# Sending each finished tile of an expert unit on its own in a mixture-of-experts kernel

## The chip, the cores and the metric

The kernel runs on one core of a Trainium2 chip. The core has five engines that run side by side, each with its own instruction stream: TensorE (PE, with its weight loads shown as PEld), VectorE (DVE), ScalarE (ACT), GpSimd (POOL) and SyncE (SP). They wait for each other through semaphores. The metric is the device time of one execution in microseconds; three timed runs and one profiled execution of the kernel before are known.

## The reference

There are 2 sequences of 1024 tokens with 256 values each. First a feed-forward layer whose last 64 outputs come from weights chosen per sequence (in the kernel: the "cond" stage). Then a router gives each token two of eight experts, and each expert is a two-layer network of width 1024. The two expert results are scaled by the router's gates and added to the input:

```python
h   = gelu(x @ fc1_w.T + fc1_b)
u   = concat([h @ fc2_w.T + fc2_b, h @ experts_w[itok].T + experts_b[itok]])   # 256 values
S   = sigmoid(u @ Wg);  G, I = top_k(S, 2)                                   # 2 of 8 experts
y_e = gelu_tanh(u @ W1[e] + b1[e]) @ W2[e] + b2[e]
out = x + sum over the two chosen e of G_e * y_e
```

## The kernel before, in words

Matrix products in 32-bit floats are made of three products of split numbers: ScalarE writes the high part of an operand (`hT`, `w1s`, `w2s`, `xT`), VectorE the low part. The kernel has two stages.

In the cond stage the 2048 tokens pass in 8 blocks of 256. GpSimd scatters the routed rows by expert into a table in device memory (`expert_rows`). The output tensor is filled with the input `x` meanwhile.

In the expert stage the rows of each expert are worked in units of 256 rows, that is 2 tiles of 128; the last unit of an expert (one that "closes" it) may have a third tile, and its adds always go out as 3 tiles. In the profiled execution there are 16 units before the last one, and 39 adds belong to them (2 for each, and a third for each of the 7 that close an expert). A word per unit (`Units`) tells every engine the expert, the number of tiles, and whether the unit closes its expert.

For each unit, TensorE runs the first layer in 8 pieces (L634, into `hps`) and, three pieces behind, the second layer (L642, into `yps`). ScalarE applies gelu (L871) and makes the high part of the hidden values (L874). VectorE makes their low part (`lo_h`, L932), which TensorE needs for the second layer.

The results of unit i-1 are finished by VectorE between the pieces of unit i, in `expert_y`: at c = 2 it takes them out of `yps` and adds the second bias (L1147, into `ysum`, a part of `rows`). At c = 3 it waits until all adds of the unit before have landed (`y_added`), and scales tile 0 by its gates (`gated`, L1152, into `ysb`). At c = 4 it scales tile 1 and, in a closing unit, tile 2, and then copies the unit's row numbers from `meta` into `yidx` (L1177). That copy raises `y_ready` once for the unit. The instructions of one engine run in the order in which they are written, so the low part of hidden piece c = 4 stands between `gated` of tile 0 and `gated` of tile 1.

GpSimd does nothing else in this stage than the adds. `add_unit` waits for `y_ready` and then issues an indirect DMA for each tile (L428): it adds the 128 rows of `ysb[:, j]` onto the rows of `out` that `yidx` names, and raises `y_added` by 16 when it has landed. Its wait goes through `hold`, which waits for a semaphore and raises another one.

The last unit has a path of its own. TensorE finishes its tiles one after another, VectorE scales them in place in `ysum` (L1255, L1257) and raises `last_ready` for each. GpSimd waits until every add of the units before has landed (`hold(y_added, ...)`, L440), because a row of the last unit may be the same output row as one that is still being added, and then issues the last three adds (L443), with a `hold` on `last_ready` before each. It ends by waiting for them.

Of the kernel before, what the change touches and what calls it, by code (L numbers as in the profile page):

```python
# [23 lines left out]
ALU = mybir.AluOpType  # L24
# [4 lines left out]
J = UNIT // P  # L29
WIDE = UNIT + P  # L30
JW = WIDE // P
# [4 lines left out]
def adaln_ffn(nc, x, itok, fc1_w, fc1_b, fc2_w, fc2_b, exp_w, exp_b, wg, w1, b1, w2, b2, out):  # L36
# [6 lines left out]
    E = wg.shape[1]  # L43
# [28 lines left out]
    with ExitStack() as ctx:  # L72
        def sb(name, shape, dt):
            return ctx.enter_context(nc.sbuf_tensor(name, shape, dt))

        def sem(name):
            return ctx.enter_context(nc.semaphore(name))
# [27 lines left out]
        meta = sb("meta", [P, MAXU + 2, JW, E + 1], F32)  # L105
        yidx = sb("yidx", [P, JW], I32)
# [95 lines left out]
        captured, y_ready, y_added = sem("captured"), sem("y_ready"), sem("y_added")  # L202
# [15 lines left out]
        def wait_past(eng, semaphore, n):  # L218

            if not isinstance(n, int) or n > 0:  # L220
                eng.wait_ge(semaphore, n)

        def unit_count(eng):
            return eng.value_load(first_i[0:1, E:E + 1], min_val=E, max_val=MAXU)

        class Units:
# [19 lines left out]
            tiles = property(lambda self: self.field(T_AT, 4))  # L246
# [119 lines left out]
        @block.gpsimd  # L366
        def _(pool):
            nc.gpsimd.memset(ones[:, :], 1.0).then_inc(const_ready, 1)
            nc.gpsimd.memset(ident[:, :], 0.0).then_inc(zeroed, 1)
            nc.gpsimd.memset(before[:, :], 1.0).then_inc(zeroed, 1)  # L370
            nc.gpsimd.memset(earlier[:, :, :], 1.0).then_inc(zeroed, 1)
            pool.wait_ge(zeroed, 3)
            nc.gpsimd.affine_select(out=ident[:, :], in_=ident[:, :], compare_op=ALU.not_equal, fill=1.0, base=0,
                                    pattern=[[-1, P]], channel_multiplier=1).then_inc(ident_ready, 1)

            nc.gpsimd.affine_select(out=before[:, :], in_=before[:, :], compare_op=ALU.is_gt, fill=0.0, base=0,
                                    pattern=[[1, P]], channel_multiplier=-1).then_inc(const_ready, 1)

            nc.gpsimd.affine_select(out=earlier[:, :, :], in_=earlier[:, :, :], compare_op=ALU.is_gt, fill=0.0,
                                    base=0, pattern=[[1, E], [-1, E]], channel_multiplier=0).then_inc(const_ready, 1)  # L380
            nc.gpsimd.iota(lane_i, [[P, JW]], base=0, channel_multiplier=1).then_inc(const_ready, 1)
            nc.gpsimd.iota(thr_i, [[UNIT, MAXT - 1]], base=WIDE, channel_multiplier=0).then_inc(const_ready, 1)
            nc.gpsimd.iota(base_i, [[R, E]], base=0, channel_multiplier=0).then_inc(const_ready, 1)
            nc.gpsimd.iota(unit_i, [[1, MAXU + 1]], base=0, channel_multiplier=0).then_inc(const_ready, 1)
            nc.gpsimd.iota(row_i, [[UNIT, MAXU + 1]], base=0, channel_multiplier=0).then_inc(const_ready, 1)
            nc.gpsimd.memset(fill[:, :, :], 0.0).then_inc(fill_ready, 1)

            def hold(semaphore, n):

                pool.wait_ge(semaphore, n)  # L390
                pool.sem_inc(pool_held, 1)

            def split_first(m):
                hi, lo = ((w1s[:, h].rearrange("p k f -> p (k f)") for h in range(2)) if m == 0 else
                          (w2s[:, 0, h].rearrange("p c d -> p (c d)") for h in range(2)))
                hold(raw_landed[m], 16)
                for n in range(PIECES):
                    part = slice(n * KD * F // PIECES, (n + 1) * KD * F // PIECES)
                    nc.gpsimd.tensor_scalar(hi[:, part], wraw[m][:, 0, part], 1.0, 0.0, ALU.mult, ALU.add
                                            ).then_inc(w_hi[m], 1)  # L400
                for n in range(PIECES):
                    part = slice(n * KD * F // PIECES, (n + 1) * KD * F // PIECES)
                    hold(w_hi[m], n + 1)
                    done = nc.gpsimd.tensor_tensor(lo[:, part], wraw[m][:, 0, part], hi[:, part].bitcast(F32),
                                                   ALU.subtract)
                done.then_inc(w_ready[m], 2 - m)

            split_first(0)
            split_first(1)

            def scatter(v, q):
                hold(slots_done, v + 1)
                for k in range(2):
                    for j in range(J):
                        pool.indirect_dma_start(xs[:, :], bass.IndirectOffsetOnAxis(ap=idx[q][:, k, j:j + 1], axis=0),  # L415
                                                xrow[q][:, j, :], None).then_inc(scattered[q], 16)

            with pool.Fori(0, NV, 2) as v:
                for q in range(2):
                    scatter(v + q, q)  # L420

            pool.wait_ge(table_ready, 1)
            pool.wait_ge(out_set, 32)

            def add_unit(i, tiles=J):
                hold(y_ready, i + 1)
                for j in range(tiles):
                    pool.indirect_dma_start(out[:, :], bass.IndirectOffsetOnAxis(ap=yidx[:, j:j + 1], axis=0),  # L428
                                            ysb[:, j, :], None, compute_op=ALU.add).then_inc(y_added, 16)

            units_of = Units(pool, "pool_word")
            with pool.Fori(0, unit_count(pool) - 1) as i:
                closed = units_of.take().closes
                with pool.If(closed > 0):
                    add_unit(i, JW)
                with pool.Else():
                    add_unit(i)
                units_of.fetch(i + 1)

            hold(y_added, pool.value_load(last_i[0:1, E - 1:E], min_val=E - 1, max_val=MAXU - 1) * (16 * J) + 16 * (E - 1))  # L440
            for j in range(JW):
                hold(last_ready, j + 1)
                pool.indirect_dma_start(out[:, :], bass.IndirectOffsetOnAxis(ap=last_idx[:, j:j + 1], axis=0),  # L443
                                        ysum[:, j, :], None, compute_op=ALU.add).then_inc(y_added, 16)
            pool.wait_ge(y_added, unit_count(pool) * (16 * J) + 16 * E)
# [465 lines left out]
        def _(dve):  # L911
# [234 lines left out]
            def evac(i, e, lo, hi):  # L1146
                nc.vector.tensor_tensor(ysum[:, lo:hi, :], yps[:, lo:hi, 0:D],  # L1147
                                        b2bc[:, bass.ds(e, 1), :].broadcast_to([P, hi - lo, D]), ALU.add
                                        ).then_inc(y_evac, 1)

            def gated(i, e, j):
                nc.vector.tensor_scalar(ysb[:, j, :], ysum[:, j, :], meta[:, bass.ds(i, 1), j, bass.ds(e, 1)],  # L1152
                                        None, ALU.mult)

            def expert_y(i, e, closed, c):


                if c == 2:
                    dve.wait_ge(y0_done, i + 1)
                    evac(i, e, 0, 1)  # L1160
                    with dve.If(closed > 0):
                        dve.wait_ge(s2_done, C * NV + C + C * i)
                        evac(i, e, 1, JW)
                    with dve.Else():
                        dve.wait_ge(s2_done, C * NV + C + C * i)
                        evac(i, e, 1, J)
                if c == 3:
                    dve.wait_ge(y_evac, NV + 2 + i * 2)
                    wait_past(dve, y_added, 16 * J * i + 16 * e)
                    gated(i, e, 0)  # L1170
                if c == 4:
                    gated(i, e, 1)
                    with dve.If(closed > 0):
                        gated(i, e, 2)
                    with dve.Else():
                        dve.nop()
                    nc.vector.tensor_copy(yidx[:, :].unsqueeze(1), meta[:, bass.ds(i, 1), :, E]).then_inc(y_ready, 1)  # L1177

            def lo_x_part(v, parity, k):
                if k == 0:  # L1180
# [64 lines left out]
            units_of = Units(dve, "dve_word")  # L1245
            expert_unit(0, 0, units_of.take())
            with dve.Fori(1, units) as i:
                this = units_of.take()
                expert_unit(i, this.expert, this, (this.expert_before, this.opens))

            i = units - 1
# [32 lines left out]
```

## Time and profile before

| what | value |
|---|---|
| three timed runs | 407.52, 409.36 and 409.83 us (median 409.36) |
| profiled execution, its own time | 407.79 us |
| its span, first to last instruction | 406.1 us |
| TensorE busy in the span | 364.2 us (90%) |
| VectorE, ScalarE, GpSimd busy | 227.6, 243.9, 119.6 us |
| mean granted TensorE clock | 0.963 of full speed |

The span is the time from the first to the last instruction; the execution's own time is 1.7 us more. "Busy" counts the time in which an engine works on data. An engine that is idle often is not a loss: the question is always which engine the others wait for in a stretch, and at the end of the kernel which chain of work ends last. The adds issued by GpSimd are shown twice in the trace: once as the engine's own work on the DMA (1.55 us in the usual case), and once as the DMA's time from issue to landing.

### The profile page before, as it was taken

What the parts mean: (1) busy time and instruction counts of PE and PEld (TensorE: products, weight loads), DVE (VectorE), ACT (ScalarE), POOL (GpSimd) and SP (SyncE); (2) the same over time, 40 slices, a digit from 0 to 9 for tenths busy, and PEclk for the clock granted to TensorE, in tenths of its full rate; (3) what the DMA queues carried; (4) which work ended last, traced back from release to release, by engine and by line L of the source; (5) the groups of instructions that cost most, each with busy time, mean ns of one, the idle gap of its engine ahead of it and who ended that gap; (6) DMA issues with size and microseconds to landing.
All of it is one profiled execution on the core that took longest, in us unless ns stands there. A gap on an engine that the chain in (4) does not pass through costs nothing.

```text
span 406.1 us, 11420 instructions
## 1 busy us (share of the span) xinstructions
PE 364.2 (90%) x2995; PEld 357.4 (88%) x2996; DVE 227.6 (56%) x630; ACT 243.9 (60%) x524; POOL 119.6 (29%) x108
## 2 busy tenths in 40 slices
PE   7899899999987786499999699999999999999950
PEld 6899899999987785499999699999999999999940
DVE  3444855565657455346677755557645544666530
ACT  4745556656631075467789776788776667687500
POOL 2250742223335100041131542113433113305251
PEclk9989989999998999599999999999999999999995
DMA  7964114121112585832648673236632232303042
GB/s 234 416 272 129 30 55 157 55 77 54 55 55 98 171 240 176 290 67 52 169 118 239 153 191 64 55 53 179 145 66 53 53 58 34 66 0 39 1 53 26
DMA packets 33353, 45.66 MB, mean 112 GB/s; under 512 B 2762, under 2 KB 29714, under 8 KB 33170
## 3 DMA queue, kind: packets, MB, share of 16 engines
q1 hardware_dynamic: 25072, 35.28, 26.8%
q0 software_dynamic: 7584, 9.85, 15.0%
q10 hardware_dynamic: 674, 0.24, 0.4%
q8 instruction: 12, 0.20, 0.2%
q14 instruction: 11, 0.09, 0.1%
HBM read 31.87 MB, written 15.59 MB: 117 GB/s over the span
## 4 chain that ended last, share of the span: by engine, by line
PE 75%; DMA 7%; issue 5%; SPq 3%; DVE 3%; ACT 2%; POOL 1%; ACTq 1%; POOLq 0%; DVEq 0%
PE hps L634 23%; PE yps L642 22%; PE yps L471 12%; PE hps L460 10%; PE xps L480 3%; DMA raw<-in_L_ffn_W 3%; DMA cbias<-in_L_cond_experts_b 2%; PE yps L585 1%; PE hps L585 1%; ACT g L871 1%; DMA expert_rows<-fill 1%; PE rL L526 1%; DMA out_rows<-ysb,yidx 1%; POOL out_rows L443 1%; SPq L323 1%
## 5 line engine op out<-in xcount | busy, mean ns | idle before, releaser
L932 DVE TENSOR_TENSOR hT<-g,hT 128x256 fp32r<-128x256 f32 (+1 forms) x200 | 91.4, 460 | 103.3 <-ACT hT L874 67.9
L634 PE MATMUL hps<-xT,w1s 128*128 (+1 forms) x816 | 134.8, 301 | 15.5 <-issue 7.7
L634 PEld LDWEIGHTS hps<-xT,w1s 128*128 128x128 f32 x816 | 115.4, 190 | 18.7 <-issue 17.0
L642 PE MATMUL yps<-w2s,hT 128*128 (+1 forms) x888 | 128.3, 283 | 0.5 <-DVE hT L932 0.5
L428 POOL DMA_INDIRECT out_rows<-ysb,yidx x39 | 64.7, 1658 | 189.6 <-DVE yidx L1177 182.6
L642 PEld LDWEIGHTS yps<-w2s,hT 128*128 128x128 f32 x888 | 116.7, 190 | 0.7 <-DVE hT L932 0.7
L871 ACT ACTIVATE g<-hps,biasT 128x256 f32<-128x256 f32 (+1 forms) x136 | 68.4, 503 | 54.5 <-PE hps L634 51.0
L874 ACT ACTIVATE hT<-g 128x256 fp32r<-128x256 f32 (+1 forms) x136 | 61.1, 450 | 4.3
L471 PE MATMUL yps<-fc2T,hT 128*128 (+1 forms) x384 | 58.4, 294 | 1.3 <-DVE rows L955 1.3
L460 PE MATMUL hps<-xT,fc1T 128*128 128x256 f32 x384 | 56.7, 287 | 0.1
L471 PEld LDWEIGHTS yps<-fc2T,hT 128*128 128x128 f32 x384 | 51.6, 194 | 1.8 <-issue 1.7
L460 PEld LDWEIGHTS hps<-xT,fc1T 128*128 128x128 f32 x384 | 50.6, 193 | 0.6 <-ACT g L774 0.4
L415 POOL DMA_INDIRECT expert_rows<-rows,idx x32 | 31.7, 991 | 53.3 <-DVE fillpos L997 45.7
L780 ACT ACTIVATE hT<-g 128x256 fp32r<-128x256 f32 x64 | 26.6, 417 | 24.5 <-PE yps L471 24.5
L774 ACT ACTIVATE g<-hps,biasT 128x256 f32<-128x256 f32 x64 | 30.2, 473 | 12.2 <-PE hps L460 11.2
L1199 DVE TENSOR_TENSOR w2s<-raw,w2s (+1 forms) x28 | 19.4, 694 | 16.4 <-ACT w2s L863 15.1
L863 ACT ACTIVATE w2s<-raw x28 | 17.7, 631 | 10.5 <-DMA raw<-in_L_ffn_W 5.4
L1193 DVE TENSOR_TENSOR w1s<-raw,w1s 128x512 fp32r<-128x512 f32 x28 | 19.3, 691 | 6.3 <-ACT w1s L863 3.5
L480 PE MATMUL xps<-ident,xu 128*128 128x128 f32 x134 | 19.8, 284 | 0.7 <-issue 0.7
L585 PE MATMUL yps<-ones 128*128 128x128 bf16 x136 | 17.1, 238 | 2.7 <-issue 1.6
L1183 DVE TENSOR_TENSOR xT<-xps,xT 128x384 f32 (+1 forms) x32 | 17.8, 555 | 1.4 <-issue 0.9
L863 ACT ACTIVATE w1s<-raw 128x512 fp32r x28 | 17.5, 626 | 0.3 <-issue 0.2
(135 smaller groups left out, 247.2 us busy)
## 6 DMA issues: line engine op xcount, KB each, us to landing
raw<-in_L_ffn_W SPq DMA_DIRECT2D x16, 1024.0 KB, 5.9
xu<-expert_rows SPq DMA_DIRECT2D x17, 397.5 KB, 3.2
expert_rows<-fill SPq DMA_DIRECT2D x8, 397.5 KB, 5.2
xu<-in_x SPq DMA_DIRECT2D x8, 256.0 KB, 2.8
raw<-in_L_cond_fc_w SPq DMA_DIRECT2D x3, 512.0 KB, 6.1
b2bc<-in_L_ffn_b SPq DMA_DIRECT2D x1, 1024.0 KB, 12.4
out_rows<-ysb,yidx POOLq DMA_INDIRECT x39, 3.9
raw<-in_L_cond_fc_w SPq DMA_DIRECT2D x2, 256.0 KB, 7.0
```

Of the source, the lines that this page charges most:

```text
L415: pool.indirect_dma_start(xs[:, :], bass.IndirectOffsetOnAxis(ap=idx[q][:, k, j:j + 1], axis=0), xrow[q][:, j, :], None).then_inc(scattere ...
L428: pool.indirect_dma_start(out[:, :], bass.IndirectOffsetOnAxis(ap=yidx[:, j:j + 1], axis=0), ysb[:, j, :], None, compute_op=ALU.add).then_ ...
L460: mm = nc.tensor.matmul(hps[:, c % 2, 0:n_rows], w[:, a, k, c * P:(c + 1) * P], cols(b, k), start=(n == 0), stop=(n == 3 * KD - 1))
L471: mm = nc.tensor.matmul(yps[:, j, 0:width], hT[:, a, c, j * P:(j + 1) * P], w(b, c), start=(c == 0 and n == 0), stop=(c == C - 1 and n == 2))
L480: mm = nc.tensor.transpose(xps[:, k, j * P:(j + 1) * P], xu[:, j, k * P:(k + 1) * P], ident[:, :])
L634: mm = nc.tensor.matmul(hps[:, c % 2, 0:n_rows], w1s[:, a, k, c * P:(c + 1) * P], xT[:, bass.ds(v % 2, 1), b, k, 0:n_rows], start=(n == 0) ...
L642: mm = nc.tensor.matmul(yps[:, j, 0:D], hT[:, a, c, j * P:(j + 1) * P], w2s[:, bass.ds(slot, 1), b, c, :], start=(c == 0 and n == 0), stop ...
L774: nc.scalar.activation(g[:, c, 0:n_rows], hps[:, c % 2, 0:n_rows], func, bias=bias).then_inc(gelu_done, 1)
L863: nc.scalar.activation(dst, src, ACT.Copy).then_inc(w_hi[m], 1)
L871: nc.scalar.activation(g[:, c, 0:n_rows], hps[:, c % 2, 0:n_rows], ACT.Gelu_apprx_tanh, bias=biasT[:, bass.ds(e * C + (C + c), 1)]).then_i ...
L874: nc.scalar.activation(hT[:, 0, c, 0:n_rows], g[:, c, 0:n_rows], ACT.Copy).then_inc(hhi_done, 1)
L932: nc.vector.tensor_tensor(hT[:, 1, c, 0:n_rows], g[:, c, 0:n_rows], hT[:, 0, c, 0:n_rows].bitcast(F32), ALU.subtract).then_inc(hsplit_done, 1)
```

## The change

The copy of the row numbers into `yidx` moves from c = 4, behind the last tile's scaling, to c = 3, ahead of tile 0's. Each scaled tile raises `y_ready` itself. GpSimd waits for each tile separately: tile j of unit i waits for the count i * 2 + e + j + 1, where e, the expert, is the number of units with a third tile that have gone before.

```diff
-            def add_unit(i, tiles=J):
-                hold(y_ready, i + 1)
+            def add_unit(i, e, tiles=J):
                 for j in range(tiles):
+                    hold(y_ready, i * J + e + (j + 1))
                     pool.indirect_dma_start(out[:, :], bass.IndirectOffsetOnAxis(ap=yidx[:, j:j + 1], axis=0),
                                             ysb[:, j, :], None, compute_op=ALU.add).then_inc(y_added, 16)
 
             units_of = Units(pool, "pool_word")
             with pool.Fori(0, unit_count(pool) - 1) as i:
-                closed = units_of.take().closes
+                this = units_of.take()
+                closed, e = this.closes, this.expert
                 with pool.If(closed > 0):
-                    add_unit(i, JW)
+                    add_unit(i, e, JW)
                 with pool.Else():
-                    add_unit(i)
+                    add_unit(i, e)
                 units_of.fetch(i + 1)
...
             def gated(i, e, j):
                 nc.vector.tensor_scalar(ysb[:, j, :], ysum[:, j, :], meta[:, bass.ds(i, 1), j, bass.ds(e, 1)],
-                                        None, ALU.mult)
+                                        None, ALU.mult).then_inc(y_ready, 1)
...
                 if c == 3:
                     dve.wait_ge(y_evac, NV + 2 + i * 2)
                     wait_past(dve, y_added, 16 * J * i + 16 * e)
+                    nc.vector.tensor_copy(yidx[:, :].unsqueeze(1), meta[:, bass.ds(i, 1), :, E])
                     gated(i, e, 0)
                 if c == 4:
                     gated(i, e, 1)
...
-                    nc.vector.tensor_copy(yidx[:, :].unsqueeze(1), meta[:, bass.ds(i, 1), :, E]).then_inc(y_ready, 1)
```

On GpSimd, inside the loop over units, the branch for a closing unit and the other one read as follows before (each row is one instruction of the program, or several alike).

```order
L428 DMA out_rows<-ysb,yidx 2432x256 [waits y_ready]
L428 DMA out_rows<-ysb,yidx 2432x256 x2
L434 UNCONDITIONAL_BRANCH
L390 REGISTER_ALU
L428 DMA out_rows<-ysb,yidx 2432x256 [waits y_ready]
L428 DMA out_rows<-ysb,yidx 2432x256
```

And after the change, where the same line has the number 430:

```order
L430 DMA out_rows<-ysb,yidx 2432x256 [waits y_ready]
L390 REGISTER_ALU
L430 DMA out_rows<-ysb,yidx 2432x256 [waits y_ready]
L390 REGISTER_ALU
L430 DMA out_rows<-ysb,yidx 2432x256 [waits y_ready]
L437 UNCONDITIONAL_BRANCH
L390 ISA
L430 DMA out_rows<-ysb,yidx 2432x256 [waits y_ready]
L390 REGISTER_ALU
L430 DMA out_rows<-ysb,yidx 2432x256 [waits y_ready]
```

Every add now has a wait of its own and a register step that works out the count; the number of adds and their order are as before.

On VectorE, from the low part of hidden piece 3 to the row numbers, before:

```order
L932 TENSOR_TENSOR hT<-g,hT 128x384 [waits hhi_done]
L1168 ISA
L221 ISA [waits y_evac]
L1152 ISA [waits y_added]
L1152 TENSOR_SCALAR ysb<-rows,meta 128x256
...
L932 TENSOR_TENSOR hT<-g,hT 128x384 [waits hhi_done]
L1152 ISA
L1152 TENSOR_SCALAR ysb<-rows,meta 128x256
L1173 COMPARE_AND_BRANCH
L1152 ISA
L1152 TENSOR_SCALAR ysb<-rows,meta 128x256
...
L1177 COPY yidx<-meta 128x3
```

And after (L935 is the low part, L1155 the scaling, L1173 the copy):

```order
L935 TENSOR_TENSOR hT<-g,hT 128x384 [waits hhi_done]
L1171 ISA
L221 ISA [waits y_evac]
L1173 ISA [waits y_added]
L1173 COPY yidx<-meta 128x3
L1155 ISA
L1155 TENSOR_SCALAR ysb<-rows,meta 128x256
...
L935 TENSOR_TENSOR hT<-g,hT 128x384 [waits hhi_done]
L1155 ISA
L1155 TENSOR_SCALAR ysb<-rows,meta 128x256
```

The copy stands one piece earlier, behind the wait for `y_added` and ahead of tile 0's scaling; nothing else changes its place.

## Rows read from the trace of the kernel before

**Rows 1.** Chain that ended last, from 382 us: start, length, what.
```profile
382.65 0.75 issue
...
387.34 3.86 DMA out_rows<-ysb,yidx
...
395.81 1.55 POOL out_rows L443
```
**Rows 2.** Busy time by stretch: (x) is instructions; then PEclk, DMA share, GB/s.
```profile
223.00:300.00 77.00, 72.56 (x603) 70.86 (x603) 48.34 (x119) 57.30 (x127) 25.34 (x16) 1.00 0.51 117
300.00:372.00 72.00, 72.00 (x568) 71.94 (x567) 40.94 (x94) 51.19 (x105) 19.85 (x13) 1.00 0.27 43
392.00:407.00 15.00, 0.00 (x0) 0.00 (x0) 0.50 (x2) 0.00 (x0) 4.65 (x3) 0.64 0.23 26
```
**Rows 3.** Waits of TensorE, 172 to 392 us: total us, times, longest us.
```profile
PE hps L634 <- ACT g L871: 2.4, 3, 1.5
PE hps L634 <- DVE xT L1183: 1.5, 2, 1.1
```
**Rows 4.** Timeline of GpSimd at the end: start us, us, what [idle before, releaser].
```profile
383.41 1.77 POOL L428 DMA_INDIRECT out_rows<-ysb,yidx  x1 [10.05 <-DVE yidx L1177]
385.48 1.55 POOL L428 DMA_INDIRECT out_rows<-ysb,yidx  x1 [0.30 <-issue]
387.34 1.55 POOL L428 DMA_INDIRECT out_rows<-ysb,yidx  x1 [0.30 <-issue]
392.10 1.55 POOL L443 DMA_INDIRECT out_rows<-rows,last_idx  x1 [3.20 <-DMA out_rows<-ysb,yidx]
393.95 1.55 POOL L443 DMA_INDIRECT out_rows<-rows,last_idx  x1 [0.30 <-issue]
```
**Rows 5.** Timeline of VectorE over the same end.
```profile
380.19 0.35 DVE L1152 TENSOR_SCALAR ysb<-rows,meta 128x256 f32<-128x256 f32 x1
381.44 0.56 DVE L932 TENSOR_TENSOR hT<-g,hT 128x384 fp32r<-128x384 f32 x1 [0.90 <-ACT hT L874]
381.92 0.61 DVE L1152 TENSOR_SCALAR ysb<-rows,meta 128x256 f32<-128x256 f32 x2
382.44 0.16 DVE L1177 CAST yidx<-meta 128x3 int32 x1
383.19 0.56 DVE L932 TENSOR_TENSOR hT<-g,hT 128x384 fp32r<-128x384 f32 x1 [0.59 <-ACT hT L874]
389.58 0.35 DVE L1257 TENSOR_SCALAR rows<-rows,meta 128x256 f32<-128x256 f32 x1
392.29 0.35 DVE L1257 TENSOR_SCALAR rows<-rows,meta 128x256 f32<-128x256 f32 x1
```
**Rows 6.** The line of the adds: instructions (ns min/median/max); landing times.
```profile
L428 POOL DMA_INDIRECT out_rows<-ysb,yidx x39: 1550/1552/2063, 176.8 to 387.3; - x39
DMA to landing us min/median/max: 3.6/3.9/7.0
```
**Rows 7.** Timelines of VectorE and GpSimd, three adds met by VectorE work.
```profile
208.85 0.77 DVE L1199 TENSOR_TENSOR w2s<-raw,w2s  x1 [0.21 <-issue]
208.89 1.55 POOL L428 DMA_INDIRECT out_rows<-ysb,yidx  x1 [14.23 <-DVE yidx L1177]
262.21 0.43 DVE L932 TENSOR_TENSOR hT<-g,hT 128x256 fp32r<-128x256 f32 x1
262.36 1.70 POOL L428 DMA_INDIRECT out_rows<-ysb,yidx  x1 [8.31 <-DVE yidx L1177]
366.86 0.69 DVE L1199 TENSOR_TENSOR w2s<-raw,w2s  x1 [0.21 <-issue]
366.92 2.06 POOL L428 DMA_INDIRECT out_rows<-ysb,yidx  x1 [14.24 <-DVE yidx L1177]
```
**Rows 8.** Timelines of VectorE and TensorE around 235 us.
```profile
235.37 0.35 DVE L1152 TENSOR_SCALAR ysb<-rows,meta 128x256 f32<-128x256 f32 x1 [1.01 <-DMA out_rows<-ysb,yidx]
236.31 0.43 DVE L932 TENSOR_TENSOR hT<-g,hT 128x256 fp32r<-128x256 f32 x1 [0.32 <-ACT hT L874]
240.15 0.98 PE L634 MATMUL hps<-xT,w1s 128*128 x6 [0.37 <-DVE xT L1183]
```

## The prediction

> **What bounds the kernel now.** I read the busy time by stretch first, then what TensorE waited for, then the end of the chain. In the expert stage TensorE is the bound: from 300 to 372 us it is busy for the whole 72.00 us, and from 223 to 300 us for 72.56 of 77 us [rows 2]. The reader is to see there that GpSimd is busy 25.34 and 19.85 us in the same stretches, so its adds lie beside the matrix work and cost nothing as such. From 172 to 392 us TensorE's waits for named engines are short: 2.4 us for the gelu and 1.5 us for the low part of x [rows 3]. GpSimd is not among those it waits for.
>
> The last 15 us are different: TensorE does nothing in them [rows 2]. The chain of waits shows what they hang on [rows 1]. Back from the last add (395.81) it goes to an add of the unit before, issued at 387.34 and landed 3.86 us later, at 391.20; it goes further back to the start of that unit's first add, which came 0.75 us of issue after GpSimd was told. GpSimd's timeline shows the same [rows 4]: it was idle 10.05 us until the row numbers were there, issued three adds at 383.41, 385.48 and 387.34, then sat idle 3.20 us until the third had landed, and issued the last three adds from 392.10. These three follow each other at 1.55 us of work and 0.30 us of gap. So the end of the kernel is set by the start of the third tile's add of the last but one unit, and this unit closes its expert.
>
> **The change at that place.** Removed is the wait of tile 0's add for the scaling of tiles 1 and 2. Before, the start signal was the end of the copy, 382.44 + 0.16 = 382.60, and the first add started at 383.41, 0.81 us later [rows 4, 5]. Now the copy stands ahead of tile 0's scaling. That scaling began at 380.19; with the copy's 0.16 ahead of it and its own 0.35 it ends at 380.70 at the latest. With the same 0.81 the first add starts at 381.51, 1.90 us earlier.
>
> The second add needs tile 1, whose scaling begins at 381.92 and takes 0.35: 382.27, plus 0.81, is 383.08. The first add holds GpSimd until 381.51 + 1.55 = 383.06 at best, plus the gap of 0.30. So from the second add on GpSimd itself is the limit, not VectorE, and the new waits are met before they are reached. The gap with a wait of its own is visible in the last three adds, each of which has one: 0.30 as well [rows 4]. I therefore charge nothing for the added waits and register steps; what hides them is the 1.55 us in which GpSimd still works on the add before. Without that cover each would cost 0.81 in place of 0.30 (a rival below).
>
> The open term is how long the adds take. Their 39 instructions took 1.55 us at least and at the median, 2.06 at most [rows 6]. The long ones have a cause that the timelines show [rows 7]: an add that starts while a VectorE subtraction is running is longer by about as much as that still lasts. One started at 262.36, 0.15 us into a subtraction of 0.43, and took 1.70; one started at 366.92 under a split that ran on for 0.63 us and took 2.06. An add that started 0.04 us after such an instruction took 1.55, and the VectorE instruction took 0.77 us where its like took 0.69. Tile 0's add would now start at 381.51, and the low part of the hidden values starts at 381.44 and runs to 382.00 [rows 5]: a collision of up to 0.5 us. With one, the first add lasts to about 383.43, the second starts at 383.73 (the next low part ends at 383.75, so it is free), and the third at 383.73 + 1.55 + 0.30 = 385.58. Without one, the second starts at 383.36 under that low part (383.19 to 383.75) and is lengthened to about 1.82 us, and the third starts at 385.48. Both ways the third add starts at 385.5 to 385.6 where it was 387.34: 1.8 us earlier. The bounds of this term: a copy that overlaps its neighbours and no collision at all (first add at 381.43, third at 381.43 + 2 * 1.85 = 385.13, 2.2 us), and a full 2.06 for both adds (381.51 + 2 * 2.36 = 386.23, 1.1 us).
>
> The Trainium skill, on the page "SBUF — State Buffer" (Who interferes with whom), says that a VectorE instruction with two SBUF inputs contends with a GpSimd instruction that reads SBUF, and that a scaling instruction may enter a two-port mode that locks GpSimd out altogether. The lengthened adds agree with the first part: 1.70 and 2.06 against 1.55. The second part would speak against this change, since the scaling of tiles 1 and 2 (381.92, 0.61 us for both) now runs under tile 0's add and would hold it up to 382.53: the gain would be some 1.1 us (a rival below). In the trace a scaling of the same width ran at 392.29 for 0.35 us under the add of 392.10, and that add took 1.55; so I leave the term at 1.8.
>
> What follows the third add moves with it. Its landing takes 3.86 us, and the median of all is 3.9 [rows 1, 6]; no weight is loaded at that time. The last unit's second tile is scaled by 389.93 [rows 5] and doesn't delay the first of the last adds, which would start at 390.3. The third tile is ready at 392.29 + 0.35 = 392.64, plus 0.81 is 393.45; its add would start at 390.3 + 2 * 1.85 = 394.0. So the tile is still in time, by 0.5 us, and the shift reaches the end in full.
>
> **The change in the units before.** Moved: 16 copies of 0.16 us, from behind the scaling to ahead of tile 0's, and so ahead of the low part of piece 4. There VectorE mostly idles for ScalarE before it (0.90 and 0.32 us in two units [rows 5, 8]), and that idle time covers the copy. In turn the low part of x, which came right behind the copy, moves up by up to 0.16 us; TensorE waited for it twice, so up to 0.3 us comes back. The one wait of VectorE for landed adds, 1.01 us at 235.37, goes; yet it idled 0.32 us right after it, so it had caught up, and nothing is gained [rows 8]. I take -0.1 us, between +0.2 (an uncovered copy here and there) and -0.5.
>
> **The sum.** -1.8 - 0.1 = -1.9 us, with bounds of -0.9 and -2.7. Against the profiled execution's own 407.79 this gives 405.9 us (its span would be 406.1 - 1.9 = 404.2 us). The timed runs of before are 407.52, 409.36 and 409.83; the profiled one lies 1.6 us under their median. I take the mean of the four, 408.6, as the level at which a new set of runs will lie, and predict 408.6 - 1.9 = 406.7 us. Rivals are given on that level too.
>
> **The rivals.**
> - Each further wait costs the whole 0.81 us, because GpSimd's instruction stream can't prepare the next add while it waits. Then the second and third adds start 1.55 + 0.81 after one another: 381.51, 383.87, 386.23. The gain is 1.1 + 0.1, the time 407.4. The gap of 0.30 in adds that have their own wait speaks against it [rows 4].
> - The scaling of tiles 1 and 2 holds up tile 0's add as the subtractions do: it ends at 382.53, 1.02 us after that add starts, so the add takes 2.57, the second starts at 384.38 and the third at 386.23. The gain is 1.1 + 0.1, the time 407.4. Against it stands the add of 392.10, which took 1.55 with a scaling beside it [rows 4, 5]. This is what the Trainium skill's second part above would do here.
> - The change doesn't reach the end: the adds start earlier, but the last landing is set by something else than the third add's issue. Time 408.6. For it speaks only the wide spread of landings, 3.6 to 7.0 us [rows 6]; against it, that the chain follows this landing and the last add started 0.9 us after it.
> - More comes back in mid-kernel: adds that end earlier leave the DMA engines to the weight loads, and TensorE's 4.4 idle us between 223 and 300 us shrink by a quarter, 1.1 us [rows 2]. Time 405.6. Against it: its waits there are for ScalarE's gelu first [rows 3].
> - Slower: the copy ahead of piece 4's low part is not covered where VectorE has no idle time before it, and TensorE gets that part late. At 0.16 us in each of 16 units this is 2.6 us, against 1.8 gained at the end: 409.4, 0.8 slower. It decides from 12 units on. Against it, TensorE waited for the low part of x and the gelu, not for that of the hidden values [rows 3], and the idle times above.
>
> **How the numbers follow.** Forecast 0.65, full wait per add 0.10, held up by the scaling 0.04, doesn't reach the end 0.07, more in mid-kernel 0.08, slower 0.06. A measurement of this kernel can tell about 0.5% from no change, which is 2.0 us, so the forecast of 1.9 (0.47%) lies just under that line. Of its 0.65 I give 0.36 to a measured gain above it, 0.28 to below, 0.01 to a loss; the mid-kernel case is all above; these two smaller gains give 0.13 to the same and 0.01 to faster; of the third case 0.05 is the same and 0.02 slower; of the slower one 0.03 is beyond the line. Together faster 0.45, same 0.49, slower 0.06. The range reaches from 404.9 (a gain of 2.7 on a low set of runs) to 408.9, past the case without gain; the slow case is left out.
>
> **What would show it.** Right: in the new profile tile 0's add of the last but one unit starts 1.6 to 2.0 us earlier relative to TensorE's last product, the third at least 1.5 us earlier, the gaps between are 0.30, GpSimd's idle time before the last three adds stays at about 3.2 us, and no landed adds hold VectorE. A gap of 0.8 between adds shows the first rival; an unchanged distance from TensorE's last product to the end, the second; new waits of TensorE for the low part of the hidden values, the slow one. I am wrong if the third add comes 1.5 us earlier and the end doesn't follow.

## The result

The changed kernel's median was 406.37 us over 15 runs (403.50 to 408.32), that of the kernel before 408.16 us over 15 runs (405.54 to 409.83). The ratio is 0.995, with a 95% interval from 0.9927 to 0.9973: 1.8 us less by the medians and 2.0 by the ratio, clear of no change and just at the 0.5% that the prediction named as the limit. Forecast were 406.7 us and a gain of 1.9 us.

The profiled execution of the changed kernel hardly shows this: 407.69 us against 407.79, a span of 406.0 us against 406.1. Timed runs of one kernel differ by 4 us, twice the effect, so one execution's total can't show it. The place at which the change acts must be read against something that lies just ahead of it. I take the start of TensorE's last 36 matmuls (the last unit's second layer). The low part that releases them came after VectorE had idled 1.20 us for ScalarE in both kernels, so the adds didn't move it. First that row in the timeline of TensorE before the change:

```profile
387.32 4.37 PE L642 MATMUL yps<-w2s,hT 128*128 128x256 f32 x36 [0.52 <-DVE hT L932]
```

And after it:

```profile
389.05 4.50 PE L645 MATMUL yps<-w2s,hT 128*128 128x256 f32 x36 [0.52 <-DVE hT L935]
```

This execution was 1.73 us late there. Of that, 1.20 us had arisen before the first expert unit was finished (its first evacuation by VectorE stands at 168.39 us, at 167.19 before), which the change doesn't touch. The other 0.53 us is a balance: by the first evacuations of the units, 0.72 us was caught up until the fifth unit, 0.96 was lost in the stretch to the sixth, and 0.29 after it. The last experiments are about the 0.96.

Here is the end on GpSimd, after the change (start, length, what, idle time before and its releaser); it answers to [rows 4]:

```profile
383.18 1.55 POOL L430 DMA_INDIRECT out_rows<-ysb,yidx  x1 [11.06 <-DVE ysb L1155]
385.14 1.77 POOL L430 DMA_INDIRECT out_rows<-ysb,yidx  x1 [0.41 <-issue]
387.22 1.55 POOL L430 DMA_INDIRECT out_rows<-ysb,yidx  x1 [0.30 <-issue]
391.94 1.55 POOL L446 DMA_INDIRECT out_rows<-rows,last_idx  x1 [3.17 <-DVE rows L1260]
393.79 1.55 POOL L446 DMA_INDIRECT out_rows<-rows,last_idx  x1 [0.30 <-issue]
395.65 1.55 POOL L446 DMA_INDIRECT out_rows<-rows,last_idx  x1 [0.30 <-issue]
```

Less 1.73, the first add of the last but one unit starts at 381.45 (383.41 before, 1.96 us earlier), the third at 385.49 (387.34, 1.85 earlier), and the last add of all at 393.92 (395.81, 1.89 earlier). From the 36 matmuls to the last add it is 6.60 us instead of 8.49. The gain sits in this distance.

VectorE at the same place; it answers to [rows 5]:

```profile
381.90 0.16 DVE L1173 CAST yidx<-meta 128x3 int32 x1
382.01 0.35 DVE L1155 TENSOR_SCALAR ysb<-rows,meta 128x256 f32<-128x256 f32 x1
383.18 0.59 DVE L935 TENSOR_TENSOR hT<-g,hT 128x384 fp32r<-128x384 f32 x1 [0.81 <-ACT hT L877]
383.69 0.89 DVE L1155 TENSOR_SCALAR ysb<-rows,meta 128x256 f32<-128x256 f32 x2
390.28 0.35 DVE L1260 TENSOR_SCALAR rows<-rows,meta 128x256 f32<-128x256 f32 x1
391.34 0.35 DVE L1260 TENSOR_SCALAR rows<-rows,meta 128x256 f32<-128x256 f32 x1
394.16 0.35 DVE L1260 TENSOR_SCALAR rows<-rows,meta 128x256 f32<-128x256 f32 x1
```

The copy stands ahead of tile 0's scaling and hides in VectorE's idle time: it still idles 0.81 us before the next low part. The scaling of tiles 1 and 2 now runs under tile 0's add and takes 0.89 us instead of 0.61. GpSimd's wait of 3.17 us before the last adds is put down to L1260, the last unit's scaling. That is one of the cases in which the named releaser is not the one that counts: tile 0 was scaled by 390.63, and 0.81 us of start lag later would be 391.44, while the add started at 391.94. The third add's landing fits (387.22 + 3.86 + 0.9 = 391.98, with the landing time and the lag of before). The profiles of the next section show that it is the landing.

In the stretches of mid-kernel TensorE is as busy as before; the rows answer to [rows 2] (columns as there):

```profile
223.00:300.00 77.00, 72.80 (x593) 70.94 (x593) 48.22 (x117) 56.77 (x125) 25.01 (x16) 0.98 0.50 113
300.00:372.00 72.00, 72.00 (x571) 71.92 (x571) 41.77 (x96) 50.52 (x105) 20.47 (x13) 1.00 0.30 50
```

TensorE is still busy for 72.00 of 72 us, and for 72.80 of 77. Its clock column says 0.98 where it said 1.00.

### The profile page after: what moved, and what is told of

The parts are those of the page before. It is cut to its first block, busy times and chain, and to the rows that moved or that the text cites. A ratio compares the mean times of both kernels' runs of the same rounds, so it can differ in the third digit from the quotient of the medians.

```text
span 406.0 us, 11466 instructions
## 1 busy us (share of the span) xinstructions
PE 365.5 (90%) x2995; PEld 359.0 (88%) x2996; DVE 229.6 (57%) x630; ACT 244.2 (60%) x524; POOL 119.8 (29%) x108
## 4 chain that ended last, share of the span: by engine, by line
PE 75%; DMA 6%; DVE 5%; issue 4%; ACT 2%; SPq 2%; ACTq 2%; POOL 1%; POOLq 0%; DVEq 0%
PE hps L637 24%; PE yps L645 22%; PE yps L474 11%; PE hps L463 11%; PE xps L483 4%; DMA raw<-in_L_ffn_W 3%; DMA wg_sb<-in_L_ffn_Wg 2%; ACT g L874 1%; DMA expert_rows<-fill 1%; PE rL L529 1%; POOL out_rows L446 1%; PE yps L502 1%; SPq L323 1%; SPq L324 0%; DVE same L972 0%
## 5 line engine op out<-in xcount | busy, mean ns | idle before, releaser
L935 DVE TENSOR_TENSOR hT<-g,hT 128x256 fp32r<-128x256 f32 (+1 forms) x200 | 91.9, 463 | 105.8 <-ACT hT L877 69.6
L474 PE MATMUL yps<-fc2T,hT 128*128 (+1 forms) x384 | 57.1, 290 | 1.3 <-DVE rows L958 1.3
L463 PE MATMUL hps<-xT,fc1T 128*128 128x256 f32 x384 | 58.1, 292 | 0.1
L463 PEld LDWEIGHTS hps<-xT,fc1T 128*128 128x128 f32 x384 | 52.2, 199 | 0.4 <-ACT g L777 0.4
L474 PEld LDWEIGHTS yps<-fc2T,hT 128*128 128x128 f32 x384 | 50.4, 190 | 1.7 <-issue 1.7
L483 PE MATMUL xps<-ident,xu 128*128 128x128 f32 x134 | 20.7, 292 | 0.1
```

The lines of the kernel that those rows point to most:

```text
L463: mm = nc.tensor.matmul(hps[:, c % 2, 0:n_rows], w[:, a, k, c * P:(c + 1) * P], cols(b, k), start=(n == 0), stop=(n == 3 * KD - 1))
L474: mm = nc.tensor.matmul(yps[:, j, 0:width], hT[:, a, c, j * P:(j + 1) * P], w(b, c), start=(c == 0 and n == 0), stop=(c == C - 1 and n == 2))
L483: mm = nc.tensor.transpose(xps[:, k, j * P:(j + 1) * P], xu[:, j, k * P:(k + 1) * P], ident[:, :])
L935: nc.vector.tensor_tensor(hT[:, 1, c, 0:n_rows], g[:, c, 0:n_rows], hT[:, 0, c, 0:n_rows].bitcast(F32), ALU.subtract).then_inc(hsplit_done, 1)
```

## The experiments

Each was timed beside the kernel before, in three groups. The first group of four kernels and the second of three ran on one chip, the third on another. "Distance" is always from the start of TensorE's last 36 matmuls to the start of the last add, from that kernel's own profile.

| kernel | distance, us | ratio to before, 95% interval |
|---|---|---|
| before, three profiles | 8.49, 8.36, 8.42 | 1 |
| changed | 6.60 | 0.995 [0.9927, 0.9973] |
| copy early, adds together | 8.33 | 0.9987 [0.9949, 1.0026] |
| one by one in all units but the last but one | 8.40 | 0.9989 [0.9957, 1.0021] |
| one by one in the last but one unit alone | 6.58 | 0.9925 [0.9887, 0.9962] |
| the same, second group | 6.52 | 0.9929 [0.9894, 0.9964] |
| changed, second group | 6.56 | 0.9937 [0.9909, 0.9966] |
| tile 0 one piece sooner | 6.29 | 0.9913 [0.9879, 0.9946] |
| tile 0 sooner, third group | 6.29 | 0.9939 [0.9907, 0.9970] |
| changed, third group | 6.45 | 0.9961 [0.9927, 0.9995] |
| all tiles sooner, last tiles in one instruction (second group) | 6.24 | 0.9970 [0.9943, 0.9998] |

The distances of one kernel differ by up to 0.15 us from profile to profile, and this is the landing of the third add. From its start to the first of the last adds it is 4.76, 4.63 and 4.69 us in the profiles of before, and 4.72, 4.68 and 4.58 in those of the changed kernel. Less that, the distance is 3.73 us in each of the former and 1.87 or 1.88 in each of the latter. So the change is worth 1.85 us there, of the 1.89 above 0.04 was a shorter landing, and the first of the last adds does follow the landing: tile 0 of the last unit was scaled 1.58 to 1.59 us after the start of the 36 matmuls in all three profiles of the changed kernel, while that add started between 2.74 and 2.89 us after it.

**The copy moved, the adds together.** From the changed kernel:

```diff
-                for j in range(tiles):
-                    hold(y_ready, i * J + e + (j + 1))
+                hold(y_ready, i * J + e + tiles)
+                for j in range(tiles):
```

> The row numbers are copied early, as in the changed kernel, but GpSimd waits for all scaled tiles of a unit before its first add. Measured from the start of TensorE's last 36 matmuls to the start of the last add, the kernel before took 8.49 us and the changed one 6.60. Theory (the gain is the earlier third add of the last but one unit): the distance goes back to 8.3 to 8.5 us (the start signal comes from the last scaling instead of the copy, at most 0.16 us sooner), the time is that of before within 0.1%. Rival (the moved copy frees VectorE and helps TensorE in mid-kernel): the time stays 0.2% or more below before, and TensorE's waits for the low part of x fall well under 1.5 us.

The 36 matmuls and the last add in its timelines of TensorE and GpSimd:

```profile
388.90 4.37 PE L645 MATMUL yps<-w2s,hT 128*128 128x256 f32 x36 [0.52 <-DVE hT L935]
393.52 1.55 POOL L446 DMA_INDIRECT out_rows<-rows,last_idx  x1 [3.04 <-DMA out_rows<-ysb,yidx]
397.23 1.55 POOL L446 DMA_INDIRECT out_rows<-rows,last_idx  x1 [0.30 <-issue]
```

The distance is 8.33 us, as the theory had it: the gain is gone with the separate waits. The ratio is 0.9987, 0.13% under before where the theory wanted 0.1% at most, and not clear of 1. Of the rival one mark seemed to show: TensorE's waits for the low part of x are one (1.0 us) where the first profile of before has two (1.5 us). But another profile of before has only one as well (1.1 us). The first of these waits, which all have, is 1.13 to 1.14 us in the three profiles of before and 1.00 to 1.01 here and in those of the changed kernel, 0.13 us shorter. That is too little for the rival's 0.2%, though the interval doesn't exclude 0.2%.

**Where in the kernel it counts.** Two kernels send the tiles one by one in only a part of the units. The core of the edit (the other kernel has the two flags swapped):

```diff
+                if not single:
+                    hold(y_ready, i * J + e + tiles)
                 for j in range(tiles):
-                    hold(y_ready, i * J + e + (j + 1))
+                    if single:
+                        hold(y_ready, i * J + e + (j + 1))
...
+                with pool.If(n_units - i > 2):
+                    one(i, closed, e, True)
+                with pool.Else():
+                    one(i, closed, e, False)
```

> Every unit sends its tiles one by one, except the last but one unit of the kernel, which waits for all its tiles. Theory: the distance from TensorE's last 36 matmuls to the last add is 8.3 to 8.5 us as before the change, and the time is that of before within 0.1%, although the adds of 15 units start 1 to 2 us sooner. Rival (a part of the gain comes from mid-kernel, adds that are out of the way of weight loads and no wait of VectorE for landed adds): 0.2% or more below before with that distance still at 8.4.

> Only the last but one unit of the kernel sends its tiles one by one; all others wait for all their tiles. Theory: the distance from TensorE's last 36 matmuls to the last add is 6.6 us as in the changed kernel and the ratio to before is 0.995 to 0.996. Rival (mid-kernel): the distance is 6.6 but the ratio is nearer to 1 than the changed kernel's 0.995 by 0.2% or more.

The last add in the kernel with all units but the last but one, and its 36 matmuls (timelines of GpSimd and TensorE):

```profile
388.61 4.50 PE L653 MATMUL yps<-w2s,hT 128*128 128x256 f32 x36 [0.52 <-DVE hT L943]
397.01 1.55 POOL L454 DMA_INDIRECT out_rows<-rows,last_idx  x1 [0.30 <-issue]
```

And in the one with the last but one unit alone:

```profile
386.70 4.37 PE L653 MATMUL yps<-w2s,hT 128*128 128x256 f32 x36 [0.52 <-DVE hT L943]
393.28 1.55 POOL L454 DMA_INDIRECT out_rows<-rows,last_idx  x1 [0.30 <-issue]
```

8.40 and 6.58 us: one unit carries the whole shift. The first kernel's time is that of before within its interval (0.11% under it, and 0.2% is not excluded), so 15 units whose adds start sooner bring nothing that can be measured. The second kernel's ratio, 0.9925, is lower than the theory's 0.995 to 0.996, not nearer to 1 as the rival wanted; the interval holds the theory's value and ends below the rival's 0.997. Whether the early adds of the other 15 units cost something was the question of the next pair, timed side by side.

> The changed kernel once more, on the same chip as the next two. Theory: 0.995 to 0.996 of before (1.6 to 2.0 us), 6.6 us from TensorE's last 36 matmuls to the last add.

> Only the last but one unit sends its tiles one by one, beside the changed kernel on the same chip. Theory (outside the last but one unit, sending the tiles one by one neither gains nor costs): the ratio is that of the changed kernel within 0.2%, and TensorE's waits between 172 and 385 us add up to the same within 0.5 us. Rival (in mid-kernel the early adds cost something, since VectorE's scaling of two tiles took 0.84 us under an add where it took 0.61): 0.2% or more below the changed kernel, with shorter waits of TensorE.

0.9937 for the changed kernel and 0.9929 for the last but one unit alone: 0.08% apart. The theory's 0.2% holds and the rival's cost doesn't show, but each interval is some 0.3% to both sides, so a cost of 0.2% isn't excluded. TensorE's waits between 172 and 385 us add up to 12.0 and 4.1 us, which misses the theory's 0.5. One wait of 7.6 us, from the start of the expert stage, falls into this stretch in the one profile only, which is 2.6 us later there; without it the sums are 4.4 and 4.1 us.

**What comes after the landed adds.** The changed kernel with tile 0 one hidden piece sooner:

```diff
-                    if before and c in (3, 4):
-                        expert_y(i - 1, *before, c)
+                    if before and c in (2, 4):
+                        expert_y(i - 1, *before, 3 if c == 2 else 4)
```

> The changed kernel with the copy and tile 0's scaling put one hidden piece earlier (behind the low part of piece 2 instead of piece 3), so that all three adds of the last but one unit start about 1.7 us sooner. Theory (the last add now waits behind something else: the last unit's own tiles, tile 0 scaled 0.8 us ahead of the first of the last adds and tile 2 only 0.3 us less than in time): GpSimd's wait before the last three adds shrinks, and the distance from TensorE's last 36 matmuls to the last add falls only from 6.60 to 6.2 to 6.3 us. Rival (the end goes on following the third add): the distance falls to 4.9 us and the time by another 0.4%.

GpSimd and TensorE in its timelines, and VectorE's scaling of the last unit's tiles:

```profile
385.64 4.37 PE L645 MATMUL yps<-w2s,hT 128*128 128x256 f32 x36 [0.52 <-DVE hT L935]
383.26 1.55 POOL L430 DMA_INDIRECT out_rows<-ysb,yidx  x1 [0.30 <-issue]
388.05 1.63 POOL L446 DMA_INDIRECT out_rows<-rows,last_idx  x1 [3.23 <-DVE rows L1260]
391.93 1.55 POOL L446 DMA_INDIRECT out_rows<-rows,last_idx  x1 [0.40 <-issue]
386.88 0.35 DVE L1260 TENSOR_SCALAR rows<-rows,meta 128x256 f32<-128x256 f32 x1
390.62 0.51 DVE L1260 TENSOR_SCALAR rows<-rows,meta 128x256 f32<-128x256 f32 x1
```

The third add starts 2.38 us ahead of the 36 matmuls (1.83 in the changed kernel), only 0.55 us sooner and not the 1.7 expected, because the second add then waits for tile 1's scaling, which had not been moved. The distance fell to 6.29 us, within the theory's 6.2 to 6.3. The rival's 4.9 us was worked out from 1.7; from 0.55 it would be 6.05, so the two lie closer together than they were meant to. The first of the last adds starts at 388.05, which is 386.88 + 0.35 for tile 0 and 0.82 of start lag; the last one at 391.93, which is 390.62 + 0.51 for tile 2 and 0.80. The last add's gap of 0.40 instead of 0.30 shows the same. Here L1260 is the releaser, but at the first of the last adds only by a little: it starts 4.79 us after the third add, in both profiles of this kernel, and where the landing decides this was 4.58 to 4.76 us. In both the distance is 6.29 us, without the landing's spread. GpSimd's wait did not shrink, 3.23 us; the expectation was wrong in that, since the wait begins earlier by about as much as it ends earlier.

**All tiles sooner, and the last tiles in one instruction.** With the edit above extended to c = 4's part, and

```diff
+                nc.vector.tensor_scalar(gb2[:, j, :], b2bc[:, E - 1, :], meta[:, bass.ds(i, 1), j, E - 1:E], None,
+                                        ALU.mult).then_inc(last_sum, 1)
...
-                nc.vector.tensor_tensor(ysum[:, j, :], yps[:, j, 0:D], b2bc[:, E - 1, :], ALU.add).then_inc(last_sum, 1)
-                dve.wait_ge(last_sum, j + 1)
-                nc.vector.tensor_scalar(ysum[:, j, :], ysum[:, j, :], meta[:, bass.ds(i, 1), j, E - 1:E], None, ALU.mult
-                                        ).then_inc(last_ready, 1)
+                nc.vector.scalar_tensor_tensor(ysum[:, j, :], yps[:, j, 0:D], meta[:, bass.ds(i, 1), j, E - 1:E],
+                                               gb2[:, j, :], ALU.mult, ALU.add).then_inc(last_ready, 1)
```

> The changed kernel with all scaling of a unit put behind the low part of piece 2, and with the last unit's tiles finished by one VectorE instruction instead of two (bias times gate is worked out ahead, then product times gate plus that). Theory (the end follows whichever is later, the landed adds or the last unit's own tiles): the adds of the last but one unit have landed before they are wanted, the first of the last adds starts 0.8 us after its tile is scaled, and the distance from TensorE's last 36 matmuls to the last add falls from 6.29 (tile 0 sooner) to 5.6 to 5.7 us; the time is 0.9 us under the changed kernel's. Rival (the landed adds go on deciding): the distance stays at 6.0 or more.

TensorE, VectorE and GpSimd in its timelines:

```profile
389.94 4.50 PE L646 MATMUL yps<-w2s,hT 128*128 128x256 f32 x36 [0.52 <-DVE hT L936]
390.25 0.88 DVE L1259 TENSOR_SCALAR raw<-b2bc,meta 128x256 f32<-128x256 f32 x3
391.17 0.98 DVE L1264 SCALAR_TENSOR_TENSOR rows<-yps,meta,raw 128x256 f32<-128x256 f32 x2
386.35 1.55 POOL L431 DMA_INDIRECT out_rows<-ysb,yidx  x1 [0.30 <-issue]
392.46 1.55 POOL L447 DMA_INDIRECT out_rows<-rows,last_idx  x1 [4.56 <-DVE rows L1264]
396.18 1.55 POOL L447 DMA_INDIRECT out_rows<-rows,last_idx  x1 [0.30 <-issue]
```

A miss: 6.24 us in place of 5.6 to 5.7, and a ratio of 0.9970. The adds had landed in good time (386.35 + 3.86 = 390.21), as the theory had it. But the preparation, three instructions of 0.88 us together, stands on VectorE right ahead of tile 0 and pushes it to 391.17, so the first of the last adds starts at 392.46. I had not counted them on that path. Tile 0 is ready 1.71 us after the start of the 36 matmuls (391.65), later than the changed kernel's 1.58. The rival's number came out for another reason than the rival's. The time was not below the changed kernel's, and the profiles put that to the units before, not to the end: TensorE reached the 36 matmuls 222.7 us after the first evacuation, and 220.7 to 221.1 us in the changed kernel's three. Why was not followed up.

**Does the change cost TensorE its clock?** After a wait of 1.5 us for a gelu, TensorE's next six matmuls took 1.00 us before the change and 1.65 us after it (timelines of TensorE, before and then after):

```profile
231.84 1.00 PE L634 MATMUL hps<-xT,w1s 128*128 x6 [1.51 <-ACT g L871]
```

```profile
232.31 1.65 PE L637 MATMUL hps<-xT,w1s 128*128 x6 [1.50 <-ACT g L874]
```

After the change the clock was granted at half there (1.2 instead of 2.4 GHz) for some 3 us; before, it stayed full. That is the 0.96 us above: the unit in which it falls takes 13.99 us from its first evacuation to the next, and 13.03 before. Two further profiles of the kernel before, and the changed kernel and tile 0 sooner once more, timed side by side:

> The kernel before, a second look. Open: in the changed kernel and in five of its variants the granted clock falls to 0.5 for 3.4 us right after TensorE's 1.5 us wait near 230 us, in the one profile of before and in that of tile 0 sooner it doesn't; that stretch takes 14.0 to 14.6 us from one unit's first evacuation to the next where it takes 12.7 to 13.0 without. Theory (which executions lose the clock there is chance, not the change): before loses it there too in at least one of two looks. Rival (the change brings it, by moving the copy ahead of a low part): before shows 13.0 us and no fall in both looks, and the change's gain at the end is in part spent there.

> The kernel before, a third look, for the same question: by the theory a fall of the clock near 230 us in this or the second look, by the rival none in either.

> Tile 0's copy and scaling one piece sooner, beside the changed kernel on the same chip. Theory (only the end differs, 6.29 us against 6.60 from TensorE's last 36 matmuls to the last add): 0.3 us, 0.1% under the changed kernel, which can't be told from none, and the fall of the clock near 230 us appears here as well. Rival (this order keeps the clock, the changed kernel's doesn't): no fall here, and 1.5 us (0.35%) or more under the changed kernel.

> The changed kernel beside tile 0 sooner on the same chip. Theory: 0.994 to 0.996 of before; whether the clock falls near 230 us is chance. Rival (the moved copy brings the fall): it falls here for the third time of three.

The stretch from 228 to 246 us by engines, granted clock in the third number from the end. Before, the profile of the front part:

```profile
228.00:246.00 18.00, 15.33 (x124) 14.54 (x124) 11.60 (x27) 12.96 (x29) 6.66 (x4) 1.00 0.75 176
```

Before, second profile, and then third profile:

```profile
228.00:246.00 18.00, 15.75 (x117) 14.96 (x115) 10.75 (x26) 12.64 (x29) 6.78 (x5) 0.91 0.70 174
```

```profile
228.00:246.00 18.00, 15.34 (x124) 14.55 (x124) 11.74 (x28) 12.93 (x29) 6.74 (x5) 1.00 0.76 176
```

The changed kernel, first and last profile:

```profile
228.00:246.00 18.00, 15.73 (x118) 15.03 (x116) 10.79 (x26) 12.86 (x29) 5.00 (x4) 0.91 0.69 169
```

```profile
228.00:246.00 18.00, 15.78 (x119) 15.11 (x117) 10.88 (x26) 12.88 (x29) 5.10 (x4) 0.91 0.72 169
```

Tile 0 sooner, beside the latter:

```profile
228.00:246.00 18.00, 15.85 (x130) 15.14 (x129) 11.81 (x29) 13.61 (x30) 4.77 (x3) 1.00 0.67 167
```

Where the clock column says 0.91, 117 to 119 matmuls are recorded in the 18 us, where it says 1.00, 124 and more. The kernel before loses the clock there too, in one profile of three, so the change isn't needed for the fall, and this mark of the theory is met. Its other mark, a fall in tile 0 sooner, is missed, and the rival's third fall of three in the changed kernel came. The changed kernel shows the fall in each of its profiles, and so do all its variants except tile 0 sooner, which shows it in neither of two.

What TensorE did before differs a little. Ahead of the wait of 1.5 us stands another one for the gelu, 2.8 us earlier. It is 0.65 to 0.66 us in the three profiles of before (one fall), 0.70 to 0.71 us in all eight of the changed kernel and of the variants with the fall, and 0.46 and 0.43 us in those of tile 0 sooner (no fall). So the change may make the fall more frequent by way of this wait; no run varies the wait alone, and with that few profiles it stays open.

What the fall costs can be read: the second profile of before and the third differ by 14.10 - 13.04 = 1.06 us in that unit, and this stays up to the 36 matmuls, 221.12 and 220.07 us after the first evacuation. If the changed kernel paid this in every run and before in a third of them, it would cost an estimated 0.7 us on average, over a third of the gain at the end. The rival's number for tile 0 sooner, 0.35% under the changed kernel, did not come out, nor did the theory's 0.1%: 0.9939 against 0.9961 is 0.22%, with intervals that overlap. In the profiles tile 0 sooner reaches the 36 matmuls 218.97 and 219.16 us after the first evacuation, the changed kernel after 220.66 to 221.13, which is as much as the rival wanted. The timed runs exclude neither.

Tile 0 sooner was below the changed kernel where both ran side by side, and its distance is shorter in both its profiles; its ratio to before is 0.9913 and 0.9939. It is the better order at the end by 0.2 to 0.3 us, and not proven to be faster as a whole.

## Why the prediction was right, and where it wasn't

**The end.** The first add was forecast 1.90 us earlier and was 1.96; the third at 385.5 to 385.6 and was at 385.49; the end was to follow in full and moved by 1.89, of which 1.85 is the third add's. That the shift at the end is of this one unit is shown by the two kernels that split the units: 8.40 and 6.58 us. The wait before the last adds, 3.2 us forecast, was 3.17.

**A step that missed.** The added waits were charged at nothing, because GpSimd would be busy longer than VectorE. This failed by 0.11 us: the gap ahead of the second add is 0.41, not 0.30. Tile 1's scaling was not done by 382.27 + 1.73 = 384.00 but by 385.14 - 0.81 = 384.33, which is 1.15 us after the first add's start; with the lag of 0.81 that makes 1.96 us from one add to the next, and the gap is 0.41 in all five profiles with this order. The cover was thinner than I took it to be, since I had looked only at what VectorE does to an add, and not at what an add does to VectorE's scaling. That the third add still started when forecast was luck in this step: an add that starts under a subtraction takes some 1.42 us plus what is left of it (1.70 with 0.28 left, 2.06 with 0.63 left, [rows 7]; 1.77 with 0.35 left here). By that estimate the second add, 0.11 us sooner, would have met 0.11 us more of the low part and ended at the same time. The prediction's words, longer by about as much as the subtraction still lasts, say some 0.13 us too much; its sum of 1.82 us already reckoned with less.

**The collision.** Of the two cases worked out, the one without a collision at the first add came: VectorE's low part started in the same moment (383.18), the add took 1.55 us, and the low part 0.59 instead of 0.56. The second add met the next low part and took 1.77. The sum of both cases differed by 0.1 us, so the time was safe from this. The rival in which the scaling holds up tile 0's add did not come: 1.55 us, with the scaling beside it. The opposite came, the add held up the scaling, 0.89 us for two tiles where 0.61 stood in [rows 5]. On the page "SBUF — State Buffer" (Who interferes with whom) the Trainium skill says of VectorE in a two-port mode and GpSimd that whichever issues first gets the shared port pair for its whole instruction, and the other fully blocks. The trace agrees in who waits, but not in how long: the scaling began at 383.69 and ended, with both tiles, at 384.58, before the add that started at 383.18 was through at 384.73.

**Mid-kernel.** Forecast were -0.1 us between +0.2 and -0.5. The mechanism named, an earlier low part of x, is in the trace, but smaller than the 0.3 us that could come back: TensorE's first wait for it is 0.13 us shorter. That the second one (0.37 us, [rows 8]) is missing can't be put to the change, as a profile of before lacks it too. VectorE's wait for landed adds (1.0, 0.5 and 1.0 us in the profiles of before) is gone, as forecast; a gain from it doesn't show. What I had not considered is the granted clock after a wait of TensorE, which is worth 1.06 us in one unit: more than the bounds of this term, if the change makes the fall more frequent. The timed runs can't tell the sum from zero: 0.9987 and 0.9989 for the two kernels without the gain at the end, each with an interval of about 0.3% to both sides.

**The slack of the last tile.** Forecast 0.5 us: 394.51 + 0.81 = 395.32 against the add's start at 395.65, 0.33 us. The kernel with tile 0 sooner took 0.31 us more off the distance and then hung on that tile.

**The level.** 408.6 was taken for a new set of runs of before; it was 408.16. The forecast time was so 0.33 us too high, and its closeness confirms the gain at the end, not the term of mid-kernel.

## What to carry to other kernels

Work that is off the critical path for the whole kernel can be on it once, at the end: here 15 of 16 units gained nothing measurable from earlier sends and one gave the whole shift of 1.9 us at the end, because its last send released the kernel's final chain. When an effect is smaller than the spread of the runs, read it as a distance in the trace from the last event that the change can't touch, and use the timed runs to see that nothing larger has moved elsewhere, here nothing above some 0.3%. Before optimising such a chain further, work out what is late next: here the slack behind it was 0.33 us. One further edit ran into just that limit, and another gained nothing more because its preparation delayed the tile that came next.

## What the runs showed of the hardware that was not expected

GpSimd's indirect add and VectorE hold each other up in both directions. An add that starts under a subtraction of VectorE is lengthened, up to 2.06 us [rows 6, 7]; and a scaling that starts while an add is running takes up to 0.64 us, where all 39 of the kernel before took 0.35 to 0.36. How long it is held has a pattern: in the changed kernel's first profile eight scalings started 0.51 to 0.66 us into an add of 1.55 us, and all eight ended 1.14 to 1.16 us after the add's start, 0.4 us before its end. One that started 0.37 us into an add took its usual 0.35. Near the end of a wait of 1.5 us TensorE's granted clock fell to 1.2 GHz in some executions of the same program and not in others; the first six matmuls then took 1.65 us instead of 1.00.
